# Key, query and value product of a graph layer moved into the second sort

## The edit

The product leaves its place behind the edge table. The normalisation of the rows moves from behind the edge table to before the first sort. GpSimd scatters the 25 tiles of rows to type order in memory (`typed_rows`). SyncE then loads, tile by tile, 128 rows in order and the weights of the tile's one type (all of key, value and query), double buffered, for a fixed 44 tiles. In the second sort, each tile takes two of the stages that follow no transposition: in one TensorE turns the rows and ScalarE copies them, in the next TensorE multiplies (the bias by a one-hot matmul; the four heads of the query accumulate in the same 56 columns) and ScalarE copies the 440 columns out. The results go to `typed_kvq` in order, come back to node order by 25 indirect gathers of GpSimd, and are stored to `kv`; the queries travel in the span rows, which grow from 4 to 60 words. The histogram of the second direction takes 4 columns per stage in place of 3. The stores of the first edge order wait behind the 44 tiles on SyncE.

```diff
+def free_stages():
+
+    stage, free = 0, []
+    for level in range(1, LEVELS + 1):
+        for j in list(range(level - 1, 8, -1)) + list(range(min(level, 9) - 1, -1, -1)):
+            if not (j == 9 or (j == 0 and level >= 9)):
+                free.append(stage)
+            stage += 1
+    return free
...
+        typed_rows = nc.dram_tensor("typed_rows", [TT * P, IN], F32, kind="Internal").ap()
+        typed_kvq = nc.dram_tensor("typed_kvq", [TT * P, WCOLS], F32, kind="Internal").ap()
...
+        ROWS1 = 4
+        STEP3 = -(-EC // ROWS1)
+        kv_step = {stage: n for n, stage in enumerate(free_stages()[2:2 + 2 * TT])}
...
+                sp.dma_start(kv[1:, HD * k + PROJ:HD * (k + 1)].rearrange("(t p) n -> p t n", p=P),
+                             zero[:, 0:TD].unsqueeze(1).to_broadcast([P, TILES, TD])).then_inc(S["s_kvz"], 16)
+            sp.dma_start(typed_rows.rearrange("(p j) n -> p j n", p=P), zero[:, 0:IN].unsqueeze(1).to_broadcast([P, TT, IN]))\
+                .then_inc(S["s_tz"], 16)
...
+            def typed_out(j):
+
+                sp.wait_ge(S["s_kout"], j + 1)
+                sp.dma_start(typed_kvq[j * P:(j + 1) * P, :], rows_o[j % 2][:, 0:WCOLS]).then_inc(s_kput[j % 2], 16)
+
+            sp.wait_ge(S["s_typed"], 16 * TILES)
+            for j in range(TT):
+                b = j % 2
+                kind = sp.value_load(tile_type_i[0:1, j:j + 1], min_val=0, max_val=TYPES - 1)
+                if j > 1:
+                    sp.wait_ge(S["s_kturn"], j - 1)
+                    sp.wait_ge(s_kin[b], 16 * (j // 2))
+                sp.dma_start(rows_g[b][:, :], typed_rows[j * P:(j + 1) * P, :]).then_inc(s_kin[b], 16)
+                if j > 1:
+                    sp.wait_ge(S["s_kprod"], j - 1)
+                    sp.wait_ge(s_kw[b], 48 * (j // 2))
+                for at, src in enumerate((Wk, Wv, Wq)):
+                    sp.dma_start(w_kvq[b][:, :, at * PROJ:(at + 1) * PROJ], src[:, :, bass.ds(kind, 1), :]
+                                 .rearrange("p k o n -> p k (o n)")).then_inc(s_kw[b], 16)
+                if j > 1:
+                    typed_out(j - 2)
+            for j in range(TT - 2, TT):
+                typed_out(j)
...
+            sp.wait_ge(S["s_back"], 16 * TILES)
+            for k in range(2):
+                sp.dma_start(kv[1:, HD * k:HD * k + PROJ].rearrange("(t p) n -> p t n", p=P),
+                             back[:, :, PROJ * k:PROJ * (k + 1)]).then_inc(S["s_kvs"], 16)
...
+            by_block = span_rows.rearrange("(b p) w -> p b w", p=P)
+            sp.dma_start(spans_i, by_block[:, :, 0:4]).then_inc(S["s_spanl"], 16)
+            sp.dma_start(qs2[:, :, :].bitcast(I32), by_block[:, :, 4:SPW]).then_inc(S["s_qs2"], 16)
...
-            for k in range(KC):
-                sp.dma_start(w_kvq[:, k, :, 0:PROJ], Wk[:, k, :, :]).then_inc(S["s_w"], 16)
-                sp.dma_start(w_kvq[:, k, :, PROJ:2 * PROJ], Wv[:, k, :, :]).then_inc(S["s_w"], 16)
-                sp.dma_start(w_kvq[:, k, :, 2 * PROJ:WCOLS], Wq[:, k, :, 0:DK]).then_inc(S["s_w"], 16)
-                sp.dma_start(q_rest[:, k, :, :], Wq[:, k, :, DK:PROJ]).then_inc(S["s_w"], 16)
-            sp.dma_start(b_kvq[0:TYPES, 0:PROJ], bk).then_inc(S["s_w"], 16)
-            sp.dma_start(b_kvq[0:TYPES, PROJ:2 * PROJ], bv).then_inc(S["s_w"], 16)
-            sp.dma_start(b_kvq[0:TYPES, 2 * PROJ:WCOLS], bq[:, 0:DK]).then_inc(S["s_w"], 16)
-            sp.dma_start(bq_rest[0:TYPES, :], bq[:, DK:PROJ]).then_inc(S["s_w"], 16)
...
-            sp.wait_ge(S["s_xn"], TILES)
-            sp.dma_start(rows_in[1:, :].rearrange("(t p) n -> p t n", p=P), xn[:, :, :]).then_inc(S["s_rin"], 16)
             pairs = tile_pairs(sp)
-            kvq, outp = passes[0:2]
-            for b in range(2):
-                sp.wait_ge(kvq[f"put{b}"], 16 * pairs)
-            for at, lo, n in ((PROJ, 0, TD), (HD + PROJ, TD, DK - TD)):
-                sp.dma_start(qs[:, :, lo:lo + n], kv[1:, at:at + n].rearrange("(t p) n -> p t n", p=P))\
-                    .then_inc(S["s_qs"], 16)
-            sp.wait_ge(S["s_qput"], 16 * BLOCKS)
-            sp.dma_start(qs2[:, :, :], qs_rows.rearrange("(b p) d -> p b d", p=P)).then_inc(S["s_qs2"], 16)
...
-            sp.wait_ge(kvq["product"], 2 * pairs)
...
+            pool.wait_ge(S["s_xn"], TILES)
+            pool.wait_ge(S["s_tz"], 16)
+            issue()
+            for t in range(TILES):
+                pool.indirect_dma_start(
+                    out=typed_rows, out_offset=bass.IndirectOffsetOnAxis(ap=typed_i[:, t:t + 1], axis=0),
+                    in_=xn[:, t, :], in_offset=None).then_inc(S["s_typed"], 16)
...
+            for b in range(2):
+                pool.wait_ge(s_kput[b], 8 * TT)
+            pool.wait_ge(S["s_hist"], EC // SG + STEP3)
+            issue()
+            for t in range(TILES):
+                pool.indirect_dma_start(
+                    out=back[:, t, :], out_offset=None, in_=typed_kvq,
+                    in_offset=bass.IndirectOffsetOnAxis(ap=typed_i[:, t:t + 1], axis=0)).then_inc(S["s_back"], 16)
+
+            pool.wait_ge(S["s_kq"], 2)
...
-            by_type(passes[0], rows_in, kv, ROW, pairs, node, node, TILES * P)
-
-
-            pool.wait_ge(S["s_qs"], 32)
-            issue()
-            for b in range(BLOCKS):
-                pool.indirect_dma_start(
-                    out=qs_rows, out_offset=bass.IndirectOffsetOnAxis(ap=order_i[:, b:b + 1], axis=0),
-                    in_=qs[:, b % TILES, :], in_offset=None).then_inc(S["s_qput"], 16)
...
+                if lo == 1:
+                    act.wait_ge(S["s_ln"], 1)
+                    act.activation(lnv[:, 4, :], lnv[:, 3, :], ACT.Sqrt).then_inc(S["s_sq"], 1)
...
-                    for c in range(min(3, EC - 3 * stage)):
-                        last = step(stage % 2, c, 1, slice(3 * stage + c, 3 * stage + c + 1))
+                    for c in range(ROWS1):
+                        last = step(stage % 2, c, 1, slice(ROWS1 * stage + c, ROWS1 * stage + c + 1))
                     last.then_inc(S["s_steps"], 1)
+                if stage in kv_step:
+                    kvq_out(*divmod(kv_step[stage], 2))
+
+            def kvq_out(j, part):
+
+                if part == 0:
+                    act.wait_ge(S["s_kturn"], j + 1)
+                    if j > 1:
+                        act.wait_ge(S["s_kprod"], j - 1)
+                    act.copy(rows_t[j % 2][:, :, :], bank[5][:, 0:IN].rearrange("p (k n) -> p k n", k=KC))\
+                        .then_inc(S["s_krows"], 1)
+                else:
+                    act.wait_ge(S["s_kprod"], j + 1)
+                    if j > 1:
+                        act.wait_ge(s_kput[j % 2], 16 * (j // 2))
+                    act.copy(rows_o[j % 2][:, 0:WCOLS], bank[7][:, 0:WCOLS]).then_inc(S["s_kout"], 1)
...
+            act.wait_ge(S["s_prep"], 7)
+            act.wait_ge(S["s_back"], 16 * TILES)
+            for l in range(2):
+                act.copy(span[:, l, :, 4:SPW], back[:, :, 2 * PROJ:WCOLS]).then_inc(S["s_kq"], 1)
...
+            def kvq(j, part):
+
+                b = j % 2
+                if part == 0:
+                    pe.wait_ge(s_kin[b], 16 * (j // 2 + 1))
+                    if j:
+                        pe.wait_ge(S["s_krows"], j)
+                    for k in range(KC):
+                        last = pe.transpose(bank[5][:, k * P:(k + 1) * P], rows_g[b][:, k * P:(k + 1) * P], ident)
+                    last.then_inc(S["s_kturn"], 1)
+                    return
+                pe.wait_ge(s_kw[b], 48 * (j // 2 + 1))
+                pe.wait_ge(S["s_krows"], j + 1)
+                if j:
+                    pe.wait_ge(S["s_kout"], j)
+                else:
+                    pe.wait_ge(S["s_kb"], 64)
+                at_q = 2 * PROJ
+                pe.matmul(bank[7][:, 0:WCOLS], type_hot[0:TYPES, j:j + 1].to_broadcast([TYPES, P]), b_kvq[0:TYPES, 0:WCOLS],
+                          start=True, stop=False)
+                for k in range(KC):
+                    pe.matmul(bank[7][:, 0:at_q], rows_t[b][:, k, :], w_kvq[b][:, k, 0:at_q], start=False, stop=False)
+                    for lo in range(at_q, WLOAD, DK):
+                        n = min(DK, WLOAD - lo)
+                        last = pe.matmul(bank[7][:, at_q:at_q + n], rows_t[b][:, k, :], w_kvq[b][:, k, lo:lo + n],
+                                         start=False, stop=(k == KC - 1 and n < DK))
+                last.then_inc(S["s_kprod"], 1)
...
+                        if stage in kv_step:
+                            kvq(*divmod(kv_step[stage], 2))
...
+            dve.wait_ge(S["s_x"], 16)
+            with dve.Fori(0, TILES, 1) as t:
+                dve.bn_stats(flat(stats[:, bass.ds(t, 1), :]), flat(xn[:, bass.ds(t, 1), :])).then_inc(S["s_dvs"], 1)
+            dve.wait_ge(S["s_dvs"], TILES)
+            ln_rest(1)
+            with dve.Fori(0, TILES, 1) as t:
+                tl, ti = flat(xn[:, bass.ds(t, 1), :]), bass.ds(t, 1)
```

(160 more changed lines are left out.)

14 lines of the change are left out of this document (1 added, 13 removed).

## The program it belongs to

```python
x = x + gnn(layernorm(x), node_type, edge_index, edge_attr, ...)
# in gnn:
K = typed_linear(x, Wk, bk, node_type)   # x @ W[t] + b[t], 256 -> 192, t the type of the row's node
Q = typed_linear(x, Wq, bq, node_type)
V = typed_linear(x, Wv, bv, node_type)
e0, e1, e2 = (time_emb(edge_attr[:, i]) for i in range(3))
k = concat([K[row], e1]).reshape(-1, 4, 56)
q = concat([Q[col], e2]).reshape(-1, 4, 56)
v = concat([V[row], e1]).reshape(-1, 4, 56)
att = einsum('ehd,ed->eh', k, q.sum(axis=1)) / sqrt(56)   # of q only the sum over heads is used
agg = segment_sum(concat([v * seg_softmax(att, col), e0]), col)   # and the same with row and col exchanged
```

## Baseline

| | us |
|---|---|
| median of 3 executions | 4108.68 |
| profiled execution | 4120.12 |
| its span in the profile | 4118.2 |
| PE busy / granted clock, 300 to 600 us | 63.12 / 0.53 |
| DVE busy, 300 to 600 us | 258.03 |
| ACT busy, 300 to 600 us | 129.98 |
| POOL busy, 300 to 600 us | 231.15 |
| PE busy / granted clock, 1124 to 1368 us (typed product) | 183.03 / 0.65 |
| DVE busy, 1124 to 1452 us | 10.75 (10.24 + 0.51) |

### Its profile

One profiled execution on the slowest core, in us unless ns is written; L12 is line 12 of the kernel. 1 busy time (PEld: TensorE's weight loads), 2 busy tenths in 40 slices (PEclk: granted clock), 3 DMA queues, 4 the chain that ended last, 5 costly groups with the idle time before them and its releaser, 6 DMA issues.

```text
span 4118.2 us, 45568 instructions
## 1 busy us (share of the span) xinstructions
PE 2025.9 (49%) x6067; PEld 1240.0 (30%) x6068; DVE 2304.9 (56%) x4463; ACT 1379.4 (33%) x3717; POOL 1931.4 (47%) x2144
## 2 busy tenths in 40 slices
PE   3311222220077147767676777766540764538881
PEld 2200111110022014444444444444320331426660
DVE  7789888862300047787777877778751007300005
ACT  6544444400011035555555545555520110102220
POOL 4077777034134525555555555555525440054430
PEclk5555555555566555565666655556755555569995
DMA  1003340393611125555455555554555120111322
GB/s 59 1 2 5 5 5 2 3 10 53 179 40 37 29 73 136 136 136 137 131 137 134 138 133 137 134 139 135 135 148 195 35 68 29 47 37 64 99 72 97
DMA packets 281240, 338.78 MB, mean 82 GB/s; under 512 B 161579, under 2 KB 225793, under 8 KB 278489
## 3 DMA queue, kind: packets, MB, share of 16 engines
q0 software_dynamic: 94240, 247.73, 22.9%
q1 hardware_dynamic: 186938, 90.45, 13.5%
HBM read 298.82 MB, written 50.70 MB: 85 GB/s over the span
## 4 chain that ended last, share of the span: by engine, by line
PE 24%; DVE 16%; issue 13%; DMA 9%; DVEq 7%; POOL 4%; SPq 2%; ACT 1%; POOLq 1%; ACTq 0%
PE bank L1193 11%; DMA rows_g<-rows_in,idx_in 3%; DVE arena L1699 3%; DVE arena L1702 3%; PE bank L1146 3%; DVE arena L1721 2%; PE bank L1184 2%; PE bank L1278 2%; PE bank L1269 1%; PE bank L1144 1%; POOL acc L764 1%; DMA rows_g<-agg_rows,idx_in 1%; POOL qs_rows L733 1%; PE bank L1217 1%; POOL dispatch L774 1%
## 5 line engine op out<-in xcount | busy, mean ns | idle before, releaser
L742 POOL DMA_INDIRECT arena<-kv,arena x896 | 878.8, 981 | 718.8 <-DVE arena L1721 394.4
L1193 PE MATMUL bank<-arena,con 128*128 128x260 f32 x1776 | 767.5, 606 | 470.9 <-DVE arena L1721 395.9
L1193 PEld LDWEIGHTS bank<-arena,con 128*128 128x128 f32 x1776 | 508.5, 300 | 739.9 <-issue 376.6
L644 POOL DMA_INDIRECT arena<-raw_rows,arena x392 | 400.3, 1021 | 254.3 <-issue 254.3
L1045 PE MATMUL bank<-arena,acc 128*25 128x129 bf16 x800 | 123.2, 310 | 509.6 <-ACT arena L796 479.1
L1184 PE MATMUL bank<-arena 40*128 40x384 f32 x476 | 301.6, 776 | 15.0 <-DVE arena L1670 14.6
L1699 DVE TENSOR_TENSOR arena<-arena 128x896 f32<-128x896 f32 x222 | 248.2, 1118 | 77.0 <-DVE arena L1694 72.2
L1134 PE MATMUL bank<-con,rows_g 128*128 128x128 f32 x156 | 49.1, 414 | 453.2 <-DMA rows_g<-rows_in,idx_in 278.7
L927 ACT ACT_TABLE_LOAD x111 | 142.4, 1283 | 361.1 <-PE bank L1184 360.7
L796 ACT ACTIVATE arena<-arena 128x129 bf16<-128x129 f32 x800 | 250.2, 394 | 22.9 <-DVE arena L1341 17.3
L1702 DVE TENSOR_REDUCE arena<-arena 128x16 f32<-128x896 f32 x222 | 241.5, 1088 | 27.1
(11 more groups left out here) (317 smaller groups left out, 3921.8 us busy)
## 6 DMA issues: line engine op xcount, KB each, us to landing
arena<-in_ew_dram SPq DMA_DIRECT2D x16, 1026.0 KB, 5.0
arena<-kv,arena POOLq DMA_INDIRECT x896, 3.3
arena<-in_Wa_dram SPq DMA_DIRECT2D x4, 2432.0 KB, 21.9
acc_rows<-acc SPq DMA_DIRECT2D x1, 6500.0 KB, 22.8
arena<-picked SPq DMA_DIRECT2D x2, 3200.0 KB, 16.9
arena<-raw_rows,arena POOLq DMA_INDIRECT x392, 2.3
ell<-arena SPq DMA_DIRECT2D x50, 80.0 KB, 1.7
arena<-in_Wk_dram SPq DMA_DIRECT2D x2, 1824.0 KB
```

Source lines behind the costliest of these rows:

```text
L644: pool.indirect_dma_start(out=sorted_rows[0][:, n, :], out_offset=None, in_=raw_rows, in_offset=bass.IndirectOffsetOnAxis(ap=edge_i[:, col ...
L742: pool.indirect_dma_start(out=rows[:, j * C + c, :], out_offset=None, in_=kv, in_offset=bass.IndirectOffsetOnAxis(ap=idx[j][:, c:c + 1], a ...
L1193: last = pe.matmul(bank[b][:, 0:PVW], ident, pv[b][:, c, :], start=(c == 0), stop=(c == C - 1))
```

## Forecast, written ahead of the run

The prediction took a chain running alone before the attention loop as the cost removed, and VectorE as the bound in both sorts: 4109 - 375 + 35 + 45 + 8 = 3822 us, range 3765 to 3900 us.

## Timing with the edit

Run time went down by 5.3%.

The kernel after took 3895.97 us (median of 4, from 3880.82 to 3899.07) against 4110.02 us before on the same chip (median of 4): a ratio of 0.9471, 95% interval 0.9443 to 0.9498, 214 us less. The two profiled executions stand 224.9 us apart (spans of 4118.2 and 3893.3 us), as that of before was one of its slower ones.

| mark on VectorE | before, us | after, us | after minus before |
|---|---|---|---|
| end of the first sort | 198.7 | 224.5 | +25.8 |
| third stage of the second sort (first with a tile) | 224.82 | 251.08 | +26.3 |
| 102nd stage (behind the last tile) | 682.10 | 836.96 | +154.9 |
| last stage of the second sort | 838.3 | 993.0 | +154.7 |
| first masked block of the edge table | 961.2 | 1118.9 | +157.7 |

The account below looks back on a forecast made before the run.

Parts of the forecast that it names:

- Off the path: Between edge table and attention loop: weight loads, tiles, query transfers and a memset leave the path, some 375 us less.
- The normalisation ahead of the first sort: Before the first sort on VectorE: normalisation, small operations and a wait for ScalarE's square root add 35 us.
- Waits behind the second sort: Behind the second sort: VectorE waits for key and value stores on SyncE and for ScalarE's copies, adding 8 us.
- The second sort: In the second sort: ScalarE must wait for a TensorE product in 44 stages, 1 us lost in each, 45 us added.
- about 5.5 us by my estimate: In the second sort: TensorE's bias, two 384-column matmuls and eight small ones come to about 5.5 us at clock 0.53.
- a stage of about 4.1 us (560 us by 136): In the second sort: the stage length, about 4.1 us, against which the product's about 5.5 us was set.
- TensorE can begin early, so I expect 1 us lost in each such stage: In the second sort's 44 stages with a product: TensorE's early start limits the loss to 1 us each, 45 us in all.
- The strongest way to end slower: In 88 second-sort stages: weight loads and products cost 5 us each, 440 us, giving about 4220 us; slower by over 0.2%: 3%.

## Afterwards

### Why the prediction was right in direction and 74 us short in size

I had forecast 3822 us, 287 us less than before, from four terms; measured were 3896 us, 214 us less. It lies inside the range of 3765 to 3900 us, near its upper end, and that is in part luck: the three smaller terms came out some 21 us better than forecast, and without them the time would have been outside. By the two traces:

- Off the path: forecast 375 us, measured 381.7 us between the edge table and the attention loop. The step held: a stage in which one chain of loads, tiles and transfers ran alone is worth its whole length once its work has another place.
- The normalisation ahead of the first sort: forecast 35 us, measured 33.9 us where it stands, of which the first sort gave 8 us back, so 25.8 us at its end, as VectorE then waited less for ScalarE (25.6 us in place of 33.3).
- Waits behind the second sort: forecast 8 us, measured 3.0 us. VectorE waits 6.7 us for ScalarE's copies of the queries, but the wait for the first chunk of edges is shorter (29.9 us in place of 42.2). The stores of key and value, which I had named as a cause, held up nothing: SyncE had issued them by 931 us, and the sort ended at 997 us.
- The second sort: forecast 45 us, measured 128.6 us. This is the step that failed, the term that was mis-sized.

It failed twice. First, the length of a product, the bias by a one-hot matmul, two matmuls of 384 columns and eight small ones for the query: "about 5.5 us by my estimate", measured 7.97 us. I had read 852 ns as the time of one 440-column matmul. The row of the profile before counts 76 of them where 38 tiles were scattered in that stretch: an f32 matmul leaves two records, and one took about 1.5 us there (57.7 us busy by 38) and 1.76 us in the sort. The bias and the two large matmuls took 4.6 us of the product and the eight small ones 3.35 us; with six of the small ones left out the product fell to 5.46 us, 0.42 us for each. By its 56 columns one would cost an eighth of the 440-column matmul, 0.2 us. Each has its own load of 128 by 128 weights, twice for f32: 704 loads for 352 matmuls. Those loads start 213 ns apart (seven stand within 1.62 us), and the small matmuls' records start 213 ns apart in step with them. The Trainium skill, "TensorE: Matmul & The Clock Gate", section "LDWEIGHTS (loading the stationary operand)", says that such a load goes by the weight's columns and not by its rows. The trace agrees as to the rows: the loads of 19 by 128 weights took 303 ns in the mean, those of 128 by 128 between 203 and 334 ns. Its figure, 107 ns for 128 columns as an estimate from the formula there, is half of the 213 ns that the trace shows for f32.

The slack was also misread, the other way: "a stage of about 4.1 us (560 us by 136)". The row behind it held 117 of the 136 stages; the sort ran from 214 to 842 us, 4.6 us a stage in the mean.

Second, "TensorE can begin early, so I expect 1 us lost in each such stage": it can't. The product waits for the histogram matmuls ahead of it, these for ScalarE's steps, these stand behind ScalarE's copy-out of the product before, and the copy that VectorE needs stands behind the same copy-out. So two stages that follow each other took 11.2 us in the mean where they had taken 8.05 us, and 110.9 us were lost in 35 such steps from tile to tile; the eight with a transposition of the sort between them lost 13.4 us, and the two stages behind the last product 4.3 us.

The main cause of the measured outcome, then: the change removes 381.7 us and pays 128.6 us of it back in the second sort, because ScalarE and TensorE pass the product around in a ring of 11.0 us per tile, 8.0 us of it the product, where the two stages that it spans had taken 8.05 us. With 8 of the product's 11 matmuls left out and everything else in place, loads, histogram and copies, the stretch of the sort fell from 574.6 to 451.7 us, against 450.3 us before the change, and the kernel to 3765 us. With the copy-out moved one stage later and all computed it fell to 508.6 us and the kernel to 3839 us (these two times beside 4129 us for the kernel before on their chip).

The strongest way to end slower was weight loads and products holding up both stages of each tile by 5 us. The transfers of the weights held up nothing: no wait of TensorE in the second sort ends at one, and with 8 of the 11 matmuls left out the same 26 MB of transfers left the sort as long as it was before. The products did hold it up, by 2.9 us a tile in the mean (128.6 us by 44) and not by 10 us.

### What to carry to other kernels

When work is moved into gaps of another engine's stage, don't ask only whether the busy times fit: follow the order of each engine's instructions around one stage and add up the ring that it closes. An engine that hands something to the bound in each stage must not wait there for a long result in the same stage; taking it out one stage later gave half of the loss back here. And before a mean is used as a price, divide the count of its row by the count of the work: an f32 matmul had two records, and one of few columns cost 0.42 us here, in step with its two weight loads and not with its columns.

### What the runs showed of the hardware

TensorE's clock stayed at the lower of its two levels, 1.2 GHz, through stretches in which it was busy for 21 to 22 of 25 us. The windows of the kernel after (stretch and its us, busy us with instructions, granted clock, DMA share, GB/s):

```profile
325.00:350.00 25.00, 22.11 (x79) 0.50 0.31 79
350.00:375.00 25.00, 20.82 (x70) 0.50 0.38 100
```

With the copy-out one stage later the same stretch reads 1.00, which would be 2.4 GHz:

```profile
325.00:350.00 25.00, 24.16 (x79) 1.00 0.37 97
350.00:375.00 25.00, 23.75 (x84) 1.00 0.37 95
```

But the matmuls do not show it. Their groups from 300 to 400 us, first of the kernel after and then of that with the late copy-out:

```profile
L1172 PE MATMUL bank<-arena,rows_t 128*128 128x384 f32 x36 | 29.5, 922 | 0.0
```

```profile
L1178 PE MATMUL bank<-arena,rows_t 128*128 128x384 f32 x40 | 32.8, 922 | 0.0
```

The mean is 922 ns in both, and the copy-outs stand 10.06 us apart in the late version where the clock reads 1.00 as well as where it reads 0.50. Elsewhere in that trace a 384-column record took down to 486 ns. The reading is at fault, and not the matmuls: that trace holds no record of the clock before 467 us, while that of the kernel after has them from 9 us on, and a stretch without a record reads 1.00. It does so even from 20 to 40 us, where TensorE ran nothing (first the kernel after, then the late copy-out):

```profile
20.00:40.00 20.00, 0.00 (x0) 0.50 0.98 300
```

```profile
20.00:40.00 20.00, 0.00 (x0) 1.00 1.06 303
```

The run with 8 of the 11 matmuls left out has the same gap up to 448 us. So by the durations the late version too ran at 1.2 GHz there, with TensorE busy for 24 of 25 us. A granted clock of 1.00 is to be checked against the duration of a known matmul before a gain is put down to it.
